# Graph layer and expert layer in one kernel: ten bias adds on TensorE, small loads on ScalarE's queue, another instruction order

### What is the reference?

```python
h   = item_feat @ W_item.T + b_item            # 10000 x 128
b   = layernorm(x) @ W_user.T + b_user
x   = x + relu(adj @ h + b)                    # adj 10000 x 10000, f32
n   = layernorm(x)
logits = n @ Wg + bg + bias                    # 8 experts, top 2, softmax over the two
hid = relu(einsum('td,edh->teh', n, W1) + b1)  # 128 -> 256
y   = einsum('teh,ehd->ted', hid, W2) + b2
x   = x + einsum('ted,te->td', y, combine)
```

### What was edited?

For ten of the twenty h groups (8, 9, 10, 11, 12, 14, 15, 17, 18, 19) TensorE writes the bias into the bank with one 512-column matmul, ones times a matrix with the bias in rows, ahead of the four item products, which then accumulate; VectorE makes both operands once. The constants, the selector, b2, the later loads of x rows, the x columns and the expert weights are issued by ScalarE instead of SyncE. Each load of 125 x rows is made as two, of 112 and 13. Places that ScalarE, VectorE and TensorE shared (X1_ROOT, X1_MEAN, LN_HI, ROUTE_SHARE, COMB, XLN_HI) have lists of their own, and all lists have new numbers; a sample of them:

```diff
+X_LOADS = (slice(0, U // 16 * 16), slice(U // 16 * 16, U))
-ADJ_LOW_BY_POOL = (51,)
+ADJ_LOW_BY_POOL = (67,)
-H_MADE = [-18, -14, -10, -6, -2, 1, 8, 12, 13, 18, 20, 23, 28, 31, 37, 43, 43, 44, 50, 60]
-H_LOW = [-17, -13, -9, -5, -1, 1, 9, 13, 15, 20, 24, 25, 30, 31, 39, 44, 45, 47, 51, 63]
+H_MADE = [-18, -14, -10, -6, -2, 0, 6, 10, 11, 15, 22, 25, 25, 29, 33, 38, 41, 41, 51, 67]
+H_LOW = [-9, -9, -8, -4, 0, 1, 8, 13, 15, 18, 22, 27, 28, 32, 33, 41, 42, 43, 54, 68]
+H_BIAS_FIRST = (8, 9, 10, 11, 12, 14, 15, 17, 18, 19)
+H_PARTS = 2
-SMALLS, SMALLS_LOW = 7, 38
-LOAD_X = [None, 74, ONE + 53]
+SMALLS, SMALLS_LOW = 9, 57
+LOAD_X = [None, ONE + 12, ONE + 37]
-W_LOAD = [12, 17, 58] + [ONE + i for i in (3, 7, 14, 26, 50)]
+W_LOAD = [18, 31, 58] + [ONE + i for i in (15, 16, 26, 30, 44)]
...
 LAYER1 (block 1)
-          [TWO + i for i in (34, 42, 51, 52, 69, 70, 71, 74)] + [TAIL_SLOT + i for i in (3, 4, 7, 8, 10, 11, 15, 23)],
+          [TWO + i for i in (35, 38, 48, 58, 66, 67, 73)] + [TAIL_SLOT + i for i in (4, 5, 8, 12, 16, 18, 25, 28, 37)],
 LAYER2 (blocks 1 and 2)
-          [TWO + i for i in (70, 75, 78)] + [TAIL_SLOT + i for i in (5, 7, 8, 9, 10, 11, 13, 16, 17, 18, 28, 29, 38)],
-          [TAIL_SLOT + i for i in (65, 69, 76, 80, 81, 85, 86, 87, 92, 119, 130, 132, 138, 159, 163, 168)]]
+          [TAIL_SLOT + i for i in (0, 6, 7, 8, 9, 14, 16, 18, 25, 29, 48, 59, 60, 77, 92, 96)],
+          [TAIL_SLOT + i for i in (112, 121, 134, 142, 150, 151, 156, 161, 176, 183, 199, 206, 210, 222, 239, 255)]]
...
 TensorE, make_h
-                for t in range(min(4, TILES - 4 * g)):
+                n = min(4, TILES - 4 * g)
+                biased = g in H_BIAS_FIRST
+                if biased:
+                    pe.wait_ge(bias_made, 1)
+                    pe.matmul(h_sums[g % len(h_sums)][:, 0:n * D], ones_rows, bias_rows[:, 0:n * D], start=True, stop=False)
+                for t in range(n):
                     mm = pe.matmul(h_sums[g % len(h_sums)][:, t * D:(t + 1) * D],
-                                   hid_sb[:, g % ITEMS, t * P:(t + 1) * P], wiT, start=True, stop=True)
+                                   hid_sb[:, g % ITEMS, t * P:(t + 1) * P], wiT, start=not biased,
+                                   stop=not biased or t == n - 1)
...
 ScalarE
+            def load_x(b):
+                act.wait_ge(x_turned, b)
+                for part in X_LOADS:
+                    act.dma_start(x_rows[part, 0:PARTS[b], :].rearrange("p q d -> p (q d)"), x[b][part])\
+                      .then_inc(x_loaded, 16)
+            def load_w(i):
+                if i == 0:
+                    act.wait_ge(select_made, 1)
+                if i == 3:
+                    act.wait_ge(x1_ready, 1)
+                if i >= 2:
+                    act.wait_ge(w_lo_made, i - 1)
+                act.dma_start(w_raw[i], (w1, w2)[i % 2][:, quarter(i // 2)]).then_inc(w_loaded[i], 16)
...
             def h_hi_part(g):
                 n = min(4, TILES - 4 * g)
-                act.wait_ge(h_full, g + 1)
+                if g in H_BIAS_FIRST:
+                    act.wait_ge(h_made, g + 1)
+                else:
+                    act.wait_ge(h_full, sum(i not in H_BIAS_FIRST for i in range(g + 1)))
...
+            def h_parts():
+                act.wait_ge(rows_made, 1)
+                act.activation(bias_rows.rearrange("p (t d) -> p t d", d=D), b_item.broadcast_to([P, 4, D]), ACT.Identity,
+                               scale=two_rows[:, :]).then_inc(bias_hi_made, 1)
...
+            act.dma_start(cst[:, :], consts).then_inc(const_loaded, 16)
+            act.dma_start(select_raw, selector).then_inc(select_loaded, 16)
+            act.dma_start(x1T[0:CR, 0, S_B2:S_END], start[0:CR, S_B2:S_END]).then_inc(b2_loaded, 16)
             for s in range(SLOTS):
+                if s in W_LOAD:
+                    load_w(W_LOAD.index(s))
...
 VectorE
+            def h_parts():
+                dve.wait_ge(const_loaded, 16)
+                dve.tensor_tensor(two_rows[:, :], ident[:, 0:1], ident[:, QUAD:QUAD + 1], ALU.add).then_inc(rows_made, 1)
+                dve.wait_ge(rows_made, 1)
+                dve.tensor_copy(ones_rows, two_rows[:, :].broadcast_to([P, P]))
+                dve.wait_ge(bias_hi_made, 1)
+                low = slice(QUAD, QUAD + 1)
+                dve.tensor_tensor(bias_rows[low, :].rearrange("p (t d) -> p t d", d=D), b_item[low].broadcast_to([1, 4, D]),
+                                  bias_rows[low, :].rearrange("p (t d) -> p t d", d=D), ALU.subtract).then_inc(bias_made, 1)
...
-                    if s == H_MADE[g]:
+                    if s == H_MADE[g] and g not in H_BIAS_FIRST:
                         h_with_bias(g)
```

More of the change, by code:

```diff
@@ L105 @@
-W_SPLIT = [23, 46, 74] + [ONE + i for i in (3, 11, 28, 32, 51)]
-W_LOW = [13, 42] + [ONE + i for i in (2, 18, 23, 24, 40, 51)]
-LAYER1 = [[ONE + i for i in (22, 27, 34, 35, 37, 42, 43, 48, 56, 57, 58, 67, 69, 75, 78)] + [TWO + 7],
-          [TWO + i for i in (34, 42, 51, 52, 69, 70, 71, 74)] + [TAIL_SLOT + i for i in (3, 4, 7, 8, 10, 11, 15, 23)],
[L110 to L123, removed]
-          [TWO + i for i in (70, 75, 78)] + [TAIL_SLOT + i for i in (5, 7, 8, 9, 10, 11, 13, 16, 17, 18, 28, 29, 38)],
-          [TAIL_SLOT + i for i in (65, 69, 76, 80, 81, 85, 86, 87, 92, 119, 130, 132, 138, 159, 163, 168)]]
@@ L126 @@
-HIGH_BY_VECTOR = [(0, 2, 3, 8, 9, 10, 12, 13), (1, 2, 5, 6, 9, 15), (1, 2, 5, 6, 8, 9, 10)]
-LOW_BY_VECTOR = [(2, 3, 4, 6, 7, 8, 9, 10), (2, 3, 10, 11, 13), (4, 5, 6, 7, 10, 11, 14, 15)]
-SLOTS = TAIL_SLOT + 193
+SMALLS, SMALLS_LOW = 9, 57
+LOAD_X = [None, ONE + 12, ONE + 37]
+LOAD_XT = [52, ONE + 64, TWO + 64]
+X_BIAS = [76, ONE + 74, TWO + 71]
+X_STATS = [None, ONE + 21, ONE + 41]
+X_ROOT = [None, ONE + 2, ONE + 27]
+X_SHIFT = [35, ONE + 24, ONE + 49]
+X_NORM = [37, ONE + 33, ONE + 50]
+TURN_X = [54, ONE + 38, ONE + 63]
@@ new lines @@
+XLN_LO = [59, ONE + 43, ONE + 68]
+USER = [67, ONE + 49, TWO + 6]
+X1 = [77, TWO + 1, TAIL_SLOT + 2]
+TURN_X1 = [ONE + 2, TWO + 8, TAIL_SLOT + 3]
+X1_SHIFT = [ONE + 3, TWO + 13, TAIL_SLOT + 6]
+X1_NORM = [ONE + 4, TWO + 17, TAIL_SLOT + 11]
+TURN_LN = [ONE + 7, TWO + 23, TAIL_SLOT + 13]
+LN_LO = [ONE + 15, TWO + 27, TAIL_SLOT + 19]
+GATE = [ONE + 11, TWO + 32, TAIL_SLOT + 32]
+ROUTE_TOP = [ONE + 11, TWO + 33, TAIL_SLOT + 38]
+ROUTE_EXP = [ONE + 12, TWO + 40, TAIL_SLOT + 48]
+TURN_C = [ONE + 18, TWO + 48, TAIL_SLOT + 63]
@@ new lines @@
+SPREAD = [ONE + 23, TWO + 52, TAIL_SLOT + 67]
+RESULT = [TWO + 57, TAIL_SLOT + 98, TAIL_SLOT + 257]
+STORE = [TAIL_SLOT + 15, TAIL_SLOT + 99, TAIL_SLOT + 262]
+X1_ROOT = [ONE + 2, TWO + 8, TAIL_SLOT + 3]
+X1_MEAN = [ONE + 2, TWO + 8, TAIL_SLOT + 3]
+LN_HI = [ONE + 6, TWO + 23, TAIL_SLOT + 13]
+ROUTE_SHARE = [ONE + 12, TWO + 40, TAIL_SLOT + 48]
+COMB = [ONE + 18, TWO + 47, TAIL_SLOT + 63]
+XLN_HI = [54, ONE + 38, ONE + 63]
+W_LOAD = [18, 31, 58] + [ONE + i for i in (15, 16, 26, 30, 44)]
+W_SPLIT = [21, 38, 74] + [ONE + i for i in (16, 24, 37, 48, 51)]
@@ new lines @@
+W_LOW = [38, 49, 78] + [ONE + i for i in (16, 21, 24, 46, 49)]
+LAYER1 = [[ONE + i for i in (21, 23, 28, 29, 31, 44, 46, 50, 54, 55, 62, 64, 66, 75)] + [TWO + i for i in (8, 10)],
+          [TWO + i for i in (35, 38, 48, 58, 66, 67, 73)] + [TAIL_SLOT + i for i in (4, 5, 8, 12, 16, 18, 25, 28, 37)],
+          [TAIL_SLOT + i for i in (48, 53, 56, 58, 60, 66, 82, 92, 97, 114, 132, 133, 140, 149, 163, 170)]]
+RELU = [[ONE + i for i in (19, 24, 25, 26, 37, 42, 43, 44, 52, 53, 57, 62, 66, 76)] + [TWO + i for i in (10, 21)],
+        [TWO + i for i in (42, 49, 54, 59, 66, 72, 76)] + [TAIL_SLOT + i for i in (2, 3, 7, 13, 20, 21, 23, 26, 33)],
+        [TAIL_SLOT + i for i in (54, 56, 59, 60, 69, 76, 83, 87, 102, 109, 124, 139, 148, 153, 162, 167)]]
@@ new lines @@
+WEIGH = [[ONE + i for i in (23, 25, 26, 35, 41, 44, 49, 50, 58, 61, 67, 70)] + [TWO + i for i in (2, 10, 11, 21)],
+         [TWO + i for i in (53, 57, 58, 62, 68, 72)] + [TAIL_SLOT + i for i in (6, 7, 10, 12, 17, 22, 26, 27, 35, 49)],
+         [TAIL_SLOT + i for i in (70, 71, 76, 78, 86, 90, 91, 100, 119, 135, 163, 171, 177, 208, 229, 230)]]
+SPLIT_HI = [[ONE + i for i in (22, 27, 28, 39, 49, 52, 59, 62, 64, 69, 77)] + [TWO + i for i in (12, 21, 22, 23, 25)],
+            [TWO + i for i in (60, 70, 71, 75)] + [TAIL_SLOT + i for i in (1, 4, 6, 7, 11, 15, 21, 24, 27, 30, 44, 60)],
+            [TAIL_SLOT + i for i in (73, 82, 84, 86, 89, 94, 109, 118, 131, 134, 152, 161, 173, 201, 218, 219)]]
@@ new lines @@
+SPLIT_LO = [[ONE + i for i in (18, 27, 28, 45, 50, 55, 58, 68, 70, 75, 78)] + [TWO + i for i in (17, 18, 30, 31, 43)],
+            [TWO + i for i in (55, 65, 70, 74, 77)] + [TAIL_SLOT + i for i in (8, 9, 15, 19, 20, 26, 31, 37, 48, 69, 73)],
+            [TAIL_SLOT + i for i in (84, 85, 89, 93, 99, 117, 128, 135, 159, 163, 184, 191, 214, 232, 245, 246)]]
+LAYER2 = [[ONE + i for i in (51, 58, 59, 60, 66, 71, 76, 78)] + [TWO + i for i in (0, 3, 5, 26, 29, 35, 36, 53)],
```

(59 more changed lines are left out.)

### What did one profiled run look like?

The page is one execution under the profiler, slowest core; times in us unless marked ns, Lnnn a source line. Parts: engine busy times, 40 slices in busy tenths (PEclk is TensorE's granted clock), DMA queues, the critical chain, the costliest instruction groups (busy, mean ns, idle before and its releaser), DMA issues.

```text
span 262.9 us, 3795 instructions; the slowest of 8 cores (253.1 to 262.9 us)
## 1 busy us (share of the span) xinstructions
PE 233.0 (89%) x1226; PEld 198.0 (75%) x1226; DVE 214.4 (82%) x395; ACT 166.9 (63%) x240; POOL 56.8 (22%) x47
## 2 busy tenths in 40 slices
PE   1876997997693999899799999999999999989995
PEld 1775987997582768688588878888788788766883
DVE  0578996899946599799695999799999876998994
ACT  1346764668618666697656986976876844738750
POOL 0100010010212303422420006310011017435551
PEclk9979999997979799999989999999999999999999
DMA  6999999979998979998987899999999500001001
GB/s 132 300 309 317 301 270 320 358 219 285 281 281 265 248 243 261 355 299 272 303 290 215 271 309 324 307 332 317 324 279 312 200 2 1 0 0 41 0 0 39
DMA packets 20232, 60.37 MB, mean 230 GB/s; under 512 B 2239, under 2 KB 3964, under 8 KB 20214
## 3 DMA queue, kind: packets, MB, share of 16 engines
q1 hardware_dynamic: 20214, 60.14, 72.7%
HBM read 59.49 MB, written 0.64 MB: 229 GB/s over the span
## 4 chain that ended last, share of the span: by engine, by line
PE 57%; DMA 21%; DVE 10%; ACT 5%; issue 5%; POOL 1%; SPq 0%; DVEq 0%; ACTq 0%; POOLq 0%
PE acc L430 14%; PE acc L432 14%; PE acc L431 14%; DMA hid_sb<-itemT_dram 10%; DMA raw<-adjT_dram 10%; DVE adj_lo L747 4%; ACT adj_hi L579 3%; PE hid L430 3%; PE hid L432 2%; PE hid L431 2%; PE hid L443 1%; PE y L430 1%; PE y L432 1%; PE y L431 1%; DVE hid_lo L884 1%
## 5 line engine op out<-in xcount | busy, mean ns | idle before, releaser
L747 DVE TENSOR_TENSOR adj_lo<-raw,adj_hi 128x1000 fp32r<-128x1000 f32 x97 | 119.0, 1248 | 19.7 <-ACT adj_hi L579 15.0
L579 ACT ACTIVATE adj_hi<-raw 128x1000 fp32r<-128x1000 f32 (+1 forms) x109 | 106.7, 991 | 35.4 <-DMA raw<-adjT_dram 24.0
L430 PE MATMUL acc<-adj_hi,h_hi 128*128 128x500 f32 (+1 forms) x234 | 87.5, 374 | 2.1 <-DVE adj_lo L747 2.1
L431 PE MATMUL acc<-adj_lo,h_hi 128*128 128x500 f32 (+1 forms) x234 | 84.9, 363 | 0.0
L432 PE MATMUL acc<-adj_hi,h_lo 128*128 128x500 f32 (+1 forms) x234 | 84.8, 362 | 0.0
L430 PEld LDWEIGHTS acc<-adj_hi,h_hi 128*128 128x128 f32 x234 | 46.2, 198 | 7.7 <-issue 2.8
L432 PEld LDWEIGHTS acc<-adj_hi,h_lo 128*128 128x128 f32 x234 | 46.1, 197 | 6.3
L431 PEld LDWEIGHTS acc<-adj_lo,h_hi 128*128 128x128 f32 x234 | 46.2, 197 | 4.7
L693 POOL TENSOR_TENSOR hid_lo<-hid_sb,hid_hi 128x500 fp32r<-128x500 f32 (+1 forms) x19 | 23.1, 1221 | 95.4 <-ACT hid_hi L579 77.7
L613 ACT ACTIVATE pre<-hid,cst 128x250 f32<-128x250 f32 (+1 forms) x32 | 18.0, 565 | 15.1 <-PE hid L432 10.5
L443 PE MATMUL hid<-x1T,hid_sb 128*128 128x128 f32 x80 | 13.9, 332 | 9.7 <-DMA hid_sb<-itemT_dram 9.7
(11 more groups left out here) (122 smaller groups left out, 306.6 us busy)
## 6 DMA issues: line engine op xcount, KB each, us to landing
raw<-adjT_dram SPq DMA_DIRECT2D x97, 500.0 KB, 7.2
hid_sb<-itemT_dram SPq DMA_DIRECT2D x19, 256.0 KB, 8.4
x1T<-w_dram SPq DMA_DIRECT2D x4, 256.0 KB, 7.8
xT_sb<-w_dram SPq DMA_DIRECT2D x4, 256.0 KB, 8.1
x_rows<-x_dram SPq DMA_DIRECT2D x2, 250.0 KB
xT_sb<-xT_dram SPq DMA_DIRECT2D x2, 250.0 KB, 6.1
raw<-adjT_dram SPq DMA_DIRECT2D x2, 250.0 KB, 4.6
raw<-adjT_dram SPq DMA_DIRECT2D x1, 375.0 KB, 7.0
```

Source lines behind the costliest of these rows:

```text
L430: pe.matmul(out, hi, m_hi, start=start, stop=False)
L431: pe.matmul(out, hi, m_lo, start=False, stop=False)
L579: return act.activation(out, in_, ACT.Copy)
L747: last = dve.tensor_tensor(adj_lo[:, c % LO_RING, 0:n], raw[:, c % RING, 0:n], adj_hi[:, c % HI_RING, 0:n], ALU.subtract)
```

### What were the times without the change?

| | before |
|---|---|
| time, median of 3 runs | 264.74 us (263.57 to 266.39) |
| the profiled execution, its own time | 264.76 us |
| span of its slowest core (core 1) | 262.9 us |
| busy PE / DVE / ACT / POOL | 233.0 / 214.4 / 166.9 / 56.8 us |
| HBM read | 59.49 MB, 229 GB/s over the span |
| chain that ended last | PE 57%, DMA 21%, DVE 10%, ACT 5% |

### Did it help?

New time over old: 1.0176, so slower.

| | before | after |
|---|---|---|
| time, median | 265.31 us (263.57 to 266.39, 4 runs) | 270.82 us (268.42 to 272.69, 4 runs) |
| ratio after / before, 95% interval | | 1.0176 (1.0122 to 1.0231) |
| span of the profiled execution's slowest core | 262.9 us | 270.7 us |
| its own time | 264.76 us | 272.69 us |
| busy PE / DVE / ACT / POOL | 233.0 / 214.4 / 166.9 / 56.8 us | 238.6 / 206.1 / 171.9 / 65.9 us |

The kernel became 1.8% slower. (The ratio leaves out disturbed runs; both profiled executions are such runs, so the traces are read for where an engine waits, and the times decide on the size.)

What follows compares the result with a forecast made beforehand. The prediction took the adjacency stream to hold the first 100 us, with VectorE nearly full between 20 and 40 us. Sum: 264.7 - 1.5 (bias) - 1.5 (small loads, first rows) - 0.7 (order) = 261.0 us, range 256 to 267.

Steps and rivals of the forecast that it cites:

- small loads no longer stand between adjacency loads with their waits: Adjacency stream: small loads cease interrupting adjacency loads; with a shorter VectorE wait for first rows, another 1.5 us gained.
- the first rows: Kernel start: VectorE's 7.0 us wait may shrink, mostly hidden behind item loads; shares 1.5 us with the small loads.
- The bias: First 100 us: ten adds leave VectorE, 6.9 us, TensorE gains at most 3.3 us; about 1.5 us kept.
- a stream of the same bytes bounds the stretch: First 100 us: no adjacency byte goes away, so most of VectorE's 6.9 us becomes idling behind loads.
- The end: Last 17.9 us: 3.2 us of idle TensorE, of which better filling can give back about 1 us.
- The order: Five more block-1 products behind the stream, block 2's spread over more places; given 0.7 us.
- The way to slower: Slot 2: VectorE waits for constants, ScalarE for VectorE, raw ring fills; near 268 us; slower by over 1% 0.24.
- never catches up: Adjacency stream, in the slower case: it pauses early when the raw ring fills and stays behind; time near 268 us.

### Why was the prediction wrong?

The prediction was 261.0 us (256 to 267), 1.4% faster than the 264.7 us before; the kernel took 270.82 us, 1.8% slower (ratio 1.0176, 1.0122 to 1.0231).

**The main cause.** The change issues the constants, weight pieces and x rows from ScalarE, at places so close to their first use that the engines which free the adjacency buffers wait out the landing. With more slots between issue and first use, with bias and queue unchanged and the order too but for four places of block 2's row statistics, the kernel took 263.82 us, ratio 0.9884 to before. That is 2.9% better than the change (1.0176 - 0.9884), the whole loss and more.

**The step that failed: "small loads no longer stand between adjacency loads with their waits", worth 1.5 us together with the first rows.** It looked at who issues a load and not at when. Before, SyncE issued the constants at 13.12 us; after, ScalarE did so at 19.59 us, behind four chunks of its own work, while VectorE's first use had moved forward to slot 2. A weight piece went out at 50.49 us for a split at 59.27 us, with ScalarE idle 4.29 us, and another at 90.82 us for 99.55 us, idle 5.93 us. Block 2's x rows went out at 117.73 us, and VectorE stood 3.69 us for them until 126.23 us. All this stood in the lists: piece 3 is loaded at ONE + 15 and split at ONE + 16, where the kernel before had issued it from ONE + 3 for ONE + 3 on an engine that reached that slot earlier. The median landing of such a load was 8.1 us before, and the diff's distances, set beside that number, show the stops. A gain of the queue did not show either: with the small loads given back to SyncE in the new slots the kernel took 263.73 us, the same within 1% as with them on ScalarE and further ahead.

That is in line with the Trainium skill, "DMA: Bandwidth & Descriptors", section "Issuing engines are not separate DMA queues", by which loads from any engine run on the same 16 DMA engines and a second issuer saves only sequencer time: here the 256 KB weight loads landed in a median of 8.5 and 8.7 us from ScalarE's queue, against 7.8 and 8.1 us from SyncE's before. Over all eight traces these medians are 7.0 to 8.9 us from ScalarE's queue and 7.2 to 8.2 us from SyncE's.

**The first rows.** VectorE's 7.0 us wait for them was hoped to shrink; it stayed 7.0 us. By the Trainium skill, same page, section "Why a DMA increments its semaphore by 16 and not by 1", a load is split over the largest number of DMA engines up to 16 that divides its rows, which gives, as an estimate by that rule, 5 for 125 rows and 16 for 112. No gain shows here: issued at 2.11 us in both kernels, the rows were first used at 7.90 us in both.

**The bias: no loss, and a gain too small to tell.** Taking ten adds of 0.69 us off VectorE was given 1.5 us of worth. The bias moved alone on the kernel before took 264.35 us, ratio 0.9966 (0.9921 to 1.0012), 0.9 us, and the interval holds both nothing and the 1.5 us; with the bias back on VectorE the changed kernel took 270.25 us, still slow. The reason given for so little, that a stream of the same bytes bounds the stretch, fits this: with the bias moved alone VectorE was 4.0 us less busy than before (210.4 against 214.4), for a median gain of 0.9 us. The cost on TensorE was put at 3.3 us at most, by the mean of narrower adjacency matmuls; the ten bias matmuls took 4.8 us in the changed kernel.

**The end: about right.** The order was given 0.7 us, for a better filled end. (It was said to move five more block-1 products behind the stream; by the two lists it is four, 21 to 25.) Behind the start of the last adjacency chunk's high part came 52.9 us before and 52.3 us after; the kernel before with only the bias moved had 53.2 us, and four other kernels with the new order had 52.2 to 52.6. TensorE was idle for 4.1 us behind 215 us before and for 3.1 us after. The loss was already complete there: that chunk was at 210.05 us before and at 218.36 us after.

**The way to slower: the right mechanism with too little weight.** It named VectorE's wait for the constants at slot 2, ScalarE waiting behind it and a ring that fills, ending near 268 us, at a chance of 0.24. The trace shows the two waits, of 3.2 and 3.6 us, and the seventh adjacency chunk reached ScalarE at 31.6 us instead of 27.5. The stream moved 118 GB/s between 30 and 35 us where it had moved 259, but not by this wait alone: the changed kernel with its small loads given back to SyncE had no such wait, a gap as long between adjacency loads (9.0 us) and 150 GB/s there, and took 263.73 us. For this early pause "never catches up" was too strong as well: the changed kernel was 9.0 us behind at the 22nd chunk and 3.4 us behind at the 28th, before the next weight piece stopped it again. With the constants alone issued earlier the kernel took 266.87 us, ratio 1.0086, so this is 0.9%; it was treated as one risk, while the same fault sat in the weight loads for another 1.2% (with them alone issued earlier 265.85 us, ratio 1.0055). The last 0.8% of the 2.9% was not split further by a run. The traces point to the x rows: in the four kernels where VectorE waited for block 2's rows three adjacency chunks (of a hundred) took 10.3 to 11.5 us to pass ScalarE there, in the four without that wait 5.2 to 6.7 us.

**What stays open.** With the loads far enough ahead the change is 1.2% faster than before (0.9884, 0.98 to 0.9968). The bias alone has 0.3% of that, not told apart from none. The kernel before had waits of its own for the weight pieces in xT_sb, 6.9 us, where the change with its loads far enough ahead has 0.2 us; whether that, the order or the split row loads bring the rest was not tried.

### What carries over to other kernels?

When a load moves to another engine's queue, compare times and not slot numbers: when the old and the new issuer reach that place, and how long a load takes to land in that stretch (here 8 to 9 us in the median, up to 11.6 us, beside the stream). Then look who waits if it is late: a wait on an engine that also frees the buffers of the main stream holds the stream up, and a load that is issued less than a landing ahead of its use causes one whatever queue it is on. Before a gap in the stream is called the cause, look for the same gap in a kernel that is not slow. And where a diff renumbers everything, first check each pair of load and first use; a risk found once is likely there several times.

### What did the runs show of the hardware?

A pause ahead of TensorE can cost it twice. On the slowest core of the changed kernel TensorE was busy 2.15 of 5 us between 25 and 30 us; in the next 5 us it was busy throughout at a granted clock of 0.50, which is 1.2 GHz, and issued 24 matmuls, against 44 in the 5 us after that at 0.99. By a rough estimate, as the matmuls differ in size, twenty at 5/44 us each are 2.3 us. In the kernel before the clock stood at 1.00 in all three stretches. In the changed kernel with its small loads given back to SyncE TensorE was busy 2.57 of 5 us in the first of them, and the clock stood at 0.75 in it and 0.91 in the next: the price of such a pause differs.

Lateness was made up here only while TensorE had idle time. The changed kernel got from 9.0 us behind at the 22nd adjacency chunk to 3.4 us at the 28th. From 130 to 215 us TensorE was busy 84.75 of 85 us, and the last chunk, at 218.36 us against 210.05 before, was still 8.3 us late.

A load of 256 KB beside the stream landed 5.7 to 10.4 us after its issue in the kernel before, from SyncE's queue, and 6.4 to 11.6 us in the changed one, from ScalarE's.
